# A two-layer graph attention on one core: the output layer's leaky step and row normalisation moved by two to three slots, half of the head evictions moved behind an exponential, and one row scaling moved from ScalarE to GpSimd

## Chip, cores and metric

The kernel runs on 1 core of a Trainium2 chip. The metric is the device time of one execution in microseconds (us), as the median of several runs; less is better. All data are float32 unless a row says otherwise.

## Reference

The program is a chain of four graph layers on x of 8 batches x 1024 nodes x 64 features, each followed by a residual and a layer normalisation. The change touches the second one alone (8 heads of a graph attention, then an output layer of the same kind):

```python
def _L1_gnn_ref(flow_x, graph, Wh, bh, W_out, b_out):
    def gat_layer(x, graph, W, b):
        h = x @ W
        s = jnp.einsum('bnd,bmd->bnm', h, h) * graph
        s = jnp.where(s == 0.0, NEG_INF, s)
        a = jax.nn.softmax(s, axis=2)
        return jnp.einsum('bnm,bmd->bnd', a, h) + b
    heads = jax.vmap(lambda W, b: gat_layer(flow_x, graph, W, b))(Wh, bh)
    H, B, N, D = heads.shape
    cat = jnp.moveaxis(heads, 0, 2).reshape(B, N, H * D)
    x = jax.nn.leaky_relu(cat, negative_slope=0.01)
    out = gat_layer(x, graph, W_out, b_out)
    return jax.nn.leaky_relu(out, negative_slope=0.01)
...
x = _layernorm(x + _L1_gnn_ref(x, adj, L1_gnn_Wh, L1_gnn_bh, L1_gnn_W_out, L1_gnn_b_out), axis=-1)
```

## The kernel before

The attention stage is `multi_head_gat`. Its work is cut into **units**: one for each batch b and head h, and one for the output layer of each batch, written (b, out). A unit is 8 **tiles** of 128 rows x 1024 columns of the score matrix. The 72 units stand in one list: the eight heads of batch 0, then for each batch the heads 0, 1, 2, the output unit of the batch before, and the heads 3 to 7; at the end come (6, out), an empty place, and (7, out). In this text a head unit is written (b, h).

Every engine runs the same loop written out by hand: `for u in units: for i in range(8)`. A pass through the inner loop is called a **slot**. Four tile buffers (`SLOTS`) go round. The path of tile i of unit u is:

- TensorE, `score` (L971): two matmuls into a PSUM buffer, issued two slots ahead; it waits until the tile two before it is masked.
- VectorE, `mask` (L1264): adds the fence of the graph and takes the row's least value; it waits for the score.
- ScalarE, `exponentials` (L1101): the exponential with the row sum.
- GpSimd, `invert` (L1222): 1 / row sum.
- The scaling by it: on GpSimd (`normalise`, L1228), or on ScalarE (`normalise`, L1108) for the tiles that `BY_ACT` names; before these are tiles 3, 5 and 7. ScalarE does it one slot late, behind the next exponential.
- VectorE, `turn` (L1276): the transpose into `g_turned`, three slots late (`LAG`), behind the mask of its slot.
- TensorE, `mix` (L1002): the matmuls with the values, 256 for a unit, dealt over the slots 3 to 7 of the next unit (`TAKES`). They begin when all 8 tiles are turned and ScalarE has emptied the PSUM banks that they write.

Then, in unit u for the head unit u - 2: ScalarE's `take` (L1117, two evictions into `g_mixed`, at the top of slot 0), TensorE's `project` (L1010, slot 0, after the score), ScalarE's `add_bias` (slot 0: for each of the halves k = 0 and 1 an eviction into `g_cat`, L1126, and one into `g_below`, L1129, which carries the leaky part), TensorE's `project_out` (L1018, slot 2, which waits for `g_biased`, raised by the `g_below` evictions), ScalarE's `g_part` (L1163, slot 2) and GpSimd's addition of it to `g_h_fold` (L1244, slot 3). TensorE's next `mix` begins only when `g_part` is copied. ScalarE also copies the next unit's query (L1156, slot 1).

For an output unit u - 2 there is no `project`. TensorE's `out_rows` (L1032, L1034, slot 2) and ScalarE's copy into `g_y` (L1175, slot 2) are followed by the leaky step on VectorE (`leaky_out`, L1280), and the layer normalisation in seven steps on GpSimd (`norm`), with two row sums on VectorE between them (`reduce`, L1285). Step 0 adds x and waits for the leaky step; step 1 waits for the sum of the mean; steps 2 and 3 subtract and square; step 4 waits for the sum of the squares, 5 is the power and 6 the product.

Each unit has one more duty now and then: in the unit (b, 6) the features of the next batch are turned and folded (`fold_x`, L978; its table is `X_AT`), which also waits for `g_biased`, in slot 1. In the unit (b, 2) the hidden features of the batch before are turned (`turn_hidden`; `HIDDEN_AT`). SyncE loads a batch's features and stores `g_y` after the seventh step.

Of the kernel before, what the change touches and what calls it, by code (L numbers as in the profile page):

```python
# [737 lines left out]
def multi_head_gat(nc, bank, io, weighted, x_in, x_out):  # L738
# [9 lines left out]
    with ctx:  # L748
# [54 lines left out]
        with nc.Block() as block:  # L803
            e = setup
# [86 lines left out]
        def place(b, h):  # L891
            return units.index((b, h))

        BY_ACT = (3, 5, 7)

        def scaled(n, by_act):

# [10 lines left out]
        def value(u):  # L908
# [1 line left out]
            return h_value if h == "out" else x_value[b % 2]  # L910

        e = events(bank, "g_x_loaded g_v_loaded g_xT_ready g_x_folded g_query_ready g_query_copied g_scored g_masked "
                         "g_powered g_inverted g_scaled_pool g_scaled_act g_turned g_mixed g_taken g_cat_ready g_biased g_part_ready "
                         "g_part_copied g_hidden g_hT_ready g_hT_copied g_h_stored g_h_loaded g_o_ready g_o_copied "
                         "g_o_leaky g_norm g_reduced g_stored g_graphed")
        X_LOADS, V_LOADS = 32, 64
# [2 lines left out]
        with nc.Block() as block:  # L919
# [174 lines left out]
            def _(act):  # L1094
# [26 lines left out]
                def add_bias(u, k):  # L1121
                    act.wait_ge(e["g_cat_ready"], 2 * heads(u) + k + 1)
                    h = units[u][1]
                    if k == 0 and heads(u) >= 1:
                        act.wait_ge(e["g_part_ready"], heads(u))
                    nc.scalar.activation(cat[:, :, 2 * k:2 * k + 2, :].rearrange("p t g n -> p t (g n)"),  # L1126
                                         ps_m[:, k, :].rearrange("p (t x) -> p t x", t=NT),
                                         ACT.Identity, bias=b_head[:, h:h + 1])
                    nc.scalar.activation(below[:, :, 2 * k:2 * k + 2, :].rearrange("p t g n -> p t (g n)"),  # L1129
                                         ps_m[:, k, :].rearrange("p (t x) -> p t x", t=NT),  # L1130
                                         ACT.Relu, bias=b_below[:, h:h + 1], scale=-0.99).then_inc(e["g_biased"], 1)

                for u in range(-1, LAST + 3):
                    for i in range(NT):
                        if i == 0 and real(u - 2):
                            take(u - 2, 0)
                            take(u - 2, 1)
                        if real(u):
                            exponentials(u, i)
                        back, tile_back = (u, i - 1) if i >= 1 else (u - 1, NT - 1)  # L1140
                        if real(back) and tile_back in BY_ACT:
                            normalise(back, tile_back)
                        if i == 0 and is_head(u - 2):
                            add_bias(u - 2, 0)
                            add_bias(u - 2, 1)
                        if i == 1:
                            if u in X_AT:
                                act.wait_ge(e["g_xT_ready"], X_AT[u] + 1)
                                nc.scalar.activation(x_fold[X_AT[u] % 2][:, :], ps_m[:, BANK_X, :], ACT.Copy).then_inc(e["g_x_folded"], 1)
                            if is_head(u - 2) and not real(u):  # L1150
                                act.wait_ge(e["g_part_ready"], heads(u - 2) + 1)
                                act.wait_ge(e["g_hidden"], heads(u - 2))
                                nc.scalar.activation(part[:, :], ps_m[:, 0, :], ACT.Copy).then_inc(e["g_part_copied"], 1)
                            if real(u + 1):
                                act.wait_ge(e["g_query_ready"], index(u + 1) + 1)
                                nc.scalar.activation(query[index(u + 1) % 2][:, :].rearrange("p (r n) -> p r n", r=2), ps_m[:, 2:4, :],  # L1156
                                                     ACT.Copy).then_inc(e["g_query_copied"], 1)
                        if i == 2:
                            if is_head(u - 2) and real(u):
                                act.wait_ge(e["g_part_ready"], heads(u - 2) + 1)  # L1160
                                if heads(u - 2) >= 1:
                                    act.wait_ge(e["g_hidden"], heads(u - 2))
                                nc.scalar.activation(part[:, :], ps_m[:, 0, :], ACT.Copy).then_inc(e["g_part_copied"], 1)  # L1163
                            if u in HIDDEN_AT:
                                b = HIDDEN_AT[u]
                                act.wait_ge(e["g_hT_ready"], b + 1)
                                if b >= 1:
                                    act.wait_ge(e["g_h_stored"], 32 * b)
                                nc.scalar.activation(h_rows[:, :, :, :].rearrange("p j f c -> p (j f c)"), ps_m[:, BANK_X, :],
                                                     ACT.Copy).then_inc(e["g_hT_copied"], 1)  # L1170
                            if is_out(u - 2):
                                act.wait_ge(e["g_o_ready"], outs(u - 2) + 1)
                                if outs(u - 2) >= 1:
                                    act.wait_ge(e["g_stored"], 32 * outs(u - 2))
                                nc.scalar.activation(y[:, :, :, :].rearrange("p j f c -> p (j f c)"), ps_m[:, BANK_X, :],  # L1175
                                                     ACT.Copy).then_inc(e["g_o_copied"], 1)

            @block.gpsimd
            def _(pool):
# [47 lines left out]
                    pool.wait_ge(e["g_inverted"], n + 1)  # L1227
                    nc.gpsimd.tensor_tensor(tile[k][:, :], tile[k][:, :], row_inv[k][:, :].broadcast_to([P, N]), ALU.mult).then_inc(e["g_scaled_pool"], 1)  # L1228

                STEPS = ((), (), (), (), (0,), (), (1, 2), (3,))  # L1230
                for u in range(-1, LAST + 4):
                    for i in range(NT):
                        if real(u):
# [3 lines left out]
                        if i == 3 and is_head(u - 2):  # L1237
# [4 lines left out]
                            else:  # L1242
                                pool.wait_ge(e["g_hidden"], heads(u - 2))
                                nc.gpsimd.tensor_tensor(h_fold[b % 2][:, :], h_fold[b % 2][:, :], part[:, :], ALU.add).then_inc(e["g_hidden"], 1)  # L1244
                        if is_out(u - 2):
                            for step in STEPS[i]:
                                norm(u - 2, step)
                        if i == 2 and is_out(u - 3):
                            for step in (4, 5, 6):
                                norm(u - 3, step)  # L1250

            @block.vector
            def _(dve):
                def whole(weights):
# [32 lines left out]
                    for u in range(LAST + 4):  # L1287
                        for i in range(NT):
                            if real(u):
                                mask(u, i)  # L1290
                            if i == 3 and is_out(u - 2):
                                leaky_out(u - 2)
                            if i == 5 and is_out(u - 2):
                                reduce(u - 2, mean, y, 1)
                            if i == 1 and is_out(u - 3):
                                reduce(u - 3, var, sq, 4)
                            back, tile_back = (u, i - LAG) if i >= LAG else (u - 1, i - LAG + NT)
                            if real(back):
                                turn(back, tile_back)

                any_weights = dve.value_load(weighted[0:1, 0:1], min_val=0, max_val=1)
                with dve.If(any_weights == 1):
# [632 lines left out]
```

## Time and profile before

| what | value |
|---|---|
| median of 3 runs | 3412.09 us (3411.65 to 3414.17) |
| the profiled execution's own time | 3410.94 us |
| its span, first to last instruction | 3408.9 us |
| mean granted TensorE clock | 0.909 |
| TensorE busy, share of the span | 83% |
| VectorE busy | 73% |
| ScalarE busy | 58% |
| GpSimd busy | 54% |

The profile is one execution. PE is TensorE, PEld its weight loads, DVE VectorE, ACT ScalarE, POOL GpSimd, SP SyncE. A group of instructions is given by line of the kernel, engine and operation, written tile <- read tiles. "Idle" is the time in which an engine had nothing running before an instruction, and the releaser is what ended it. Averages over the span mix four different stages, so the stretch from 1119 to 2777 us, which is the attention stage's loop, is read by itself.

### The profile page before, as it was taken

To read this page: it belongs to the slowest core of one execution; us is meant where nothing else is said; L and a number is where in the kernel's file an instruction comes from. 1 tells how busy PE (TensorE), PEld (TensorE's weight loads), DVE (VectorE), ACT (ScalarE), POOL (GpSimd) and SP (SyncE) were. 2 spreads that over 40 slices of the span, in tenths; PEclk is the share of its full clock that TensorE was granted. 3 is DMA by queue.
4 is the path that set the end of the run, shared out by engine and by line. 5 is a ranking of instruction groups with operands and counts; after the bars stand their busy time and mean duration, and the time that the engine had idled before them with its cause. 6 is when DMAs were issued, how large, how long until landed. Compare 5 with 4: busy or idle time off the path is not lost. (4 is left out here: it accounts for less than half of the span.)

```text
span 3408.9 us, 64746 instructions
## 1 busy us (share of the span) xinstructions
PE 2825.8 (83%) x26735; PEld 1399.5 (41%) x26735; DVE 2488.1 (73%) x2756; ACT 1987.8 (58%) x2680; POOL 1835.6 (54%) x1396
## 2 busy tenths in 40 slices
PE   3776776776774899999998999999899839699998
PEld 2432433333332344444444444444444427555443
DVE  4595794894893788888888888888888621220898
ACT  0495694693791677787776877778677621130111
POOL 0395593693792566766667666676666533310000
PEclk7798888888886899999999999999999969869999
DMA  4000000000002202002020010202001030120000
GB/s 157 6 1 7 7 1 7 6 0 6 6 0 65 32 2 33 2 2 36 2 36 2 16 22 2 36 2 36 2 2 21 4 99 1 37 76 1 3 10 13
DMA packets 170360, 67.91 MB, mean 20 GB/s; under 512 B 155490, under 2 KB 164962, under 8 KB 170082
## 3 DMA queue, kind: packets, MB, share of 16 engines
q1 hardware_dynamic: 170082, 63.96, 8.9%
q8 instruction: 204, 3.34, 0.4%
q14 instruction: 74, 0.61, 0.1%
HBM read 49.26 MB, written 14.68 MB: 19 GB/s over the span
## 5 line engine op out<-in xcount | busy, mean ns | idle before, releaser
L1264 DVE CUSTOM_DVE_ANT_0 g_tile<-g_ps_s,g_fence 128x1024 f32<-128x1024 f32 x576 | 705.1, 1224 | 123.7 <-PE g_ps_s L971 43.6
L1276 DVE STREAM_TRANSPOSE g_turned<-g_tile 128x1024 f32<-128x1024 f32 x576 | 714.5, 1241 | 81.1 <-POOL g_tile L1228 44.9
L1228 POOL TENSOR_TENSOR g_tile<-g_tile,g_row_inv 128x1024 f32<-128x1024 f32 x360 | 684.5, 1901 | 28.2
L1101 ACT ACTIVATE g_tile<-g_tile,g_least 128x1024 f32<-128x1024 f32 x576 | 663.2, 1157 | 62.3 <-DVE g_least L1264 62.0
L647 POOL TENSOR_TENSOR h_weighted<-h_elu,h_coef 128x1024 f32<-128x1024 f32 x256 | 610.7, 2386 | 126.6 <-DVE h_elu L622 95.1
L971 PE MATMUL g_ps_s<-g_x_fold,g_query 64*128 64x512 f32 x2048 | 580.0, 645 | 41.7 <-DVE g_least L1264 40.6
L1222 POOL TENSOR_TENSOR g_row_inv<-g_row_sum,g_minus_one 128x1 f32<-128x1 f32 x576 | 315.8, 552 | 524.7 <-ACT g_tile L1101 524.4
L1002 PE MATMUL g_ps_m<-g_turned,g_x_value 32*64 32x256 f32 x16384 | 527.4, 384 | 34.2 <-ACT g_part L1163 28.8
L1002 PEld LDWEIGHTS g_ps_m<-g_turned,g_x_value 32*64 32x64 f32 x16384 | 343.0, 132 | 320.3 <-issue 272.4
L583 PE MATMUL h_ps_c<-h_hT_high,h_pick 128*128 128x512 f32 x512 | 250.4, 489 | 165.6 <-DVE h_gate_h L612 59.0
L622 DVE SCALAR_TENSOR_TENSOR h_elu<-h_ps_m,h_reluv 128x1024 f32<-128x1024 f32 x256 | 313.4, 1224 | 33.4 <-ACT h_ps_m L638 9.1
L1108 ACT ACTIVATE g_tile<-g_tile,g_row_inv 128x1024 f32<-128x1024 f32 x216 | 247.5, 1146 | 109.5 <-POOL g_row_inv L1222 108.8
L971 PEld LDWEIGHTS g_ps_s<-g_x_fold,g_query 64*128 64x128 f32 x2048 | 162.3, 188 | 298.0 <-issue 190.5
L583 PEld LDWEIGHTS h_ps_c<-h_hT_high,h_pick 128*128 128x128 f32 x512 | 106.9, 209 | 310.4 <-DVE h_gate_h L612 93.7
L1771 PE MATMUL k_ps_a<-k_pool_w,k_gT 128*128 128x512 f32 x512 | 230.3, 593 | 0.0
L584 PE MATMUL h_ps_c<-h_hT_rest,h_pick 128*128 128x512 f32 x512 | 227.3, 444 | 0.0
L1679 POOL TENSOR_TENSOR k_rstd<-k_var,k_minus_half 128x8 f32<-128x8 f32 x8 | 13.1, 1638 | 386.8 <-DVE k_var L1866 386.8
L1117 ACT ACTIVATE g_mixed<-g_ps_m 128x512 f32<-128x512 f32 x144 | 78.1, 594 | 218.6 <-PE g_ps_m L1002 218.6
L593 PE MATMUL h_ps_g<-h_weighted,h_collect 128*32 128x512 f32 x1024 | 160.1, 755 | 32.7 <-POOL h_weighted L647 32.4
L399 POOL TENSOR_TENSOR h_hT_rest<-h_hT,h_hT_high 128x1024 fp32r<-128x1024 f32 x4 | 13.0, 3256 | 229.3 <-ACT h_hT_high L479 229.3
L1771 PEld LDWEIGHTS k_ps_a<-k_pool_w,k_gT 128*128 128x128 f32 x512 | 92.4, 190 | 92.4 <-issue 92.3
L1010 PE MATMUL g_ps_m<-g_mixed,g_w_head 128*128 128x512 f32 x256 | 127.0, 618 | 1.2 <-ACT g_mixed L1117 1.2
(308 smaller groups left out, 4058.0 us busy)
## 6 DMA issues: line engine op xcount, KB each, us to landing
g_x_value<-x SPq DMA_DIRECT2D x32, 256.0 KB, 6.2
g_h_value<-g_hidden SPq DMA_DIRECT2D x32, 256.0 KB, 5.6
a_adj<-in_adj SPq DMA_DIRECT2D x8, 512.0 KB, 6.8
adjT<-a_adjT SPq DMA_DIRECT2D x8, 512.0 KB
h_adjT<-adjT SPq DMA_DIRECT2D x1, 4096.0 KB, 15.3
g_graph<-in_adj SPq DMA_DIRECT2D x1, 4096.0 KB
c_adjT<-adjT SPq DMA_DIRECT2D x1, 4096.0 KB, 12.9
k_adjT<-adjT SPq DMA_DIRECT2D x1, 4096.0 KB
```

What stands on the lines that cost most here:

```text
L583: nc.tensor.matmul(ps_c[i % 2][:, cols], pick[:, feature(i), :], hT_high[:, cols], start=True, stop=False)
L622: nc.vector.scalar_tensor_tensor(elu1[i % 2][:, :], ps_e[:, :], 1.0, reluv[i % 2][:, :], ALU.min, ALU.add).then_inc(f["h_elu_ready"], 1)
L647: nc.gpsimd.tensor_tensor(weighted[(j % 2) * QUADS + g][:, :], elu1[i % 2][:, :], coef[:, :], ALU.mult).then_inc(f["h_w_ready"], 1)
L971: mm = nc.tensor.matmul(ps_s[n % 2][:, r * HN:(r + 1) * HN], query[index(u) % 2][half, i * P:(i + 1) * P], score_rhs(u)[half, :], start=Tr ...
L1002: mm = nc.tensor.matmul(ps_m[k * C:(k + 1) * C, g, 0:NT * ROWS], value(u)[rows, m, :], turned[index(u) % 2][rows, m, :, :].rearrange("p t ...
L1101: nc.scalar.activation(tile[k][:, :], tile[k][:, :], ACT.Exp, bias=least[k][:, :], scale=-1.0, accum_out=row_sum[k][:, :]).then_inc(e["g_p ...
L1108: nc.scalar.activation(tile[k][:, :], tile[k][:, :], ACT.Copy, scale=row_inv[k][:, :]).then_inc(e["g_scaled_act"], 1)
L1222: nc.gpsimd.tensor_tensor(row_inv[k][:, :], row_sum[k][:, :], minus_one[:, :], ALU.pow).then_inc(e["g_inverted"], 1)
L1228: nc.gpsimd.tensor_tensor(tile[k][:, :], tile[k][:, :], row_inv[k][:, :].broadcast_to([P, N]), ALU.mult).then_inc(e["g_scaled_pool"], 1)
L1264: nc.vector.tensor_tensor_reduce(out=tile[k][:, :], in0=ps_s[n % 2][:, :], in1=fence[:, i, :], scale=1.0, scalar=-LOWEST, op0=ALU.add, op1 ...
L1276: nc.vector.transpose(turned[index(u) % 2][:, :, i, :], tile[n % SLOTS][:, :].rearrange("p (m n) -> p m n", n=ROWS)).then_inc(e["g_turned" ...
L1771: mm = nc.tensor.matmul(ps_a[w % 2][:, cols], gT[w % 2][:, q, :], pool_w[:, q, m * D // 2:(m + 1) * D // 2, :].rearrange("p d o -> p (d o) ...
```

## The change

Four things are edited, all in `multi_head_gat`:

1. `BY_ACT` is (3, 5, 6): tile 7 is scaled on GpSimd, tile 6 on ScalarE.
2. `add_bias` keeps the two `g_cat` evictions in slot 0; the two `g_below` evictions go into a new function `fall`, called in slot 1 behind that slot's exponential. A new semaphore `g_above` is raised by the former.
3. On VectorE, `turn` comes right behind the mask of its slot, and the three operations of the output layer come behind it: the leaky step in slot 5 of u - 2 (before: slot 3), the mean's sum in slot 1 of u - 3 (before: slot 5 of u - 2), the squares' sum in slot 5 of u - 3 (before: slot 1 of u - 3).
4. On GpSimd, step 0 is in slot 6 of u - 2 (before: slot 4), steps 1 and 2 in slot 2 and step 3 in slot 3 of u - 3 (before: slots 6 and 7 of u - 2), steps 4 to 6 in slot 6 of u - 3 (before: slot 2).

```diff
-        BY_ACT = (3, 5, 7)
+        BY_ACT = (3, 5, 6)
...
                     nc.scalar.activation(cat[:, :, 2 * k:2 * k + 2, :].rearrange("p t g n -> p t (g n)"),
                                          ps_m[:, k, :].rearrange("p (t x) -> p t x", t=NT),
-                                         ACT.Identity, bias=b_head[:, h:h + 1])
+                                         ACT.Identity, bias=b_head[:, h:h + 1]).then_inc(e["g_above"], 1)
+
+                def fall(u, k):
+                    h = units[u][1]
                     nc.scalar.activation(below[:, :, 2 * k:2 * k + 2, :].rearrange("p t g n -> p t (g n)"),
...
                         if i == 0 and is_head(u - 2):
                             add_bias(u - 2, 0)
                             add_bias(u - 2, 1)
+                        if i == 1 and is_head(u - 2):
+                            fall(u - 2, 0)
+                            fall(u - 2, 1)
...
-                STEPS = ((), (), (), (), (0,), (), (1, 2), (3,))
...
-                        if is_out(u - 2):
-                            for step in STEPS[i]:
-                                norm(u - 2, step)
+                        if i == 6 and is_out(u - 2):
+                            norm(u - 2, 0)
                         if i == 2 and is_out(u - 3):
-                            for step in (4, 5, 6):
-                                norm(u - 3, step)
+                            norm(u - 3, 1)
+                            norm(u - 3, 2)
+                        if i == 3 and is_out(u - 3):
+                            norm(u - 3, 3)
+                        if i == 6 and is_out(u - 3):
+                            norm(u - 3, 4)
+                            norm(u - 3, 5)
+                            norm(u - 3, 6)
...
                                 mask(u, i)
-                            if i == 3 and is_out(u - 2):
-                                leaky_out(u - 2)
-                            if i == 5 and is_out(u - 2):
-                                reduce(u - 2, mean, y, 1)
-                            if i == 1 and is_out(u - 3):
-                                reduce(u - 3, var, sq, 4)
                             back, tile_back = (u, i - LAG) if i >= LAG else (u - 1, i - LAG + NT)
                             if real(back):
                                 turn(back, tile_back)
+                            if i == 5 and is_out(u - 2):
+                                leaky_out(u - 2)
+                            if i == 1 and is_out(u - 3):
+                                reduce(u - 3, mean, y, 1)
+                            if i == 5 and is_out(u - 3):
+                                reduce(u - 3, var, sq, 4)
```

ScalarE, slots 0 to 2 of a unit whose unit before last is a head; before (L1117 is the take, L1101 an exponential, L1108 the scaling of tile 7, L1126 and L1129 the evictions, L1156 the query, L1163 `g_part`):

```order
L1117 ACTIVATE g_mixed<-g_ps_m 128x2x8x32 x2
L1101 ACTIVATE g_tile,g_row_sum<-g_tile,g_least 128x1024
L1108 ACTIVATE g_tile<-g_tile,g_row_inv 128x1024
L1126 ACTIVATE g_cat<-g_ps_m,g_b_head 128x8x64
L1129 ACTIVATE g_below<-g_ps_m,g_b_below 128x8x64
L1126 ACTIVATE g_cat<-g_ps_m,g_b_head 128x8x64
L1129 ACTIVATE g_below<-g_ps_m,g_b_below 128x8x64
L1101 ACTIVATE g_tile,g_row_sum<-g_tile,g_least 128x1024
L1156 ACTIVATE g_query<-g_ps_m 128x1024
L1101 ACTIVATE g_tile,g_row_sum<-g_tile,g_least 128x1024
L1163 ACTIVATE g_part<-g_ps_m 128x512
```

The same place in the changed kernel:

```order
L1117 ACTIVATE g_mixed<-g_ps_m 128x2x8x32 x2
L1101 ACTIVATE g_tile,g_row_sum<-g_tile,g_least 128x1024
L1126 ACTIVATE g_cat<-g_ps_m,g_b_head 128x8x64 x2
L1101 ACTIVATE g_tile,g_row_sum<-g_tile,g_least 128x1024
L1132 ACTIVATE g_below<-g_ps_m,g_b_below 128x8x64 x2
L1162 ACTIVATE g_query<-g_ps_m 128x1024
L1101 ACTIVATE g_tile,g_row_sum<-g_tile,g_least 128x1024
L1169 ACTIVATE g_part<-g_ps_m 128x512
```

One scaling has left the path from the take to the second `g_below` eviction, and one exponential has come onto it.

GpSimd, where step 0 of an output unit stands; first before (L1222 the inversion, L1228 the scaling, L1191 step 0, L1194 to L1200 steps 1 to 3):

```order
L1222 TENSOR_TENSOR g_row_inv<-g_row_sum,g_minus_one 128x1 x2
L1228 TENSOR_TENSOR g_tile<-g_tile,g_row_inv 128x1024
L1191 TENSOR_TENSOR g_y<-g_y,g_x_rows 128x512
L1222 TENSOR_TENSOR g_row_inv<-g_row_sum,g_minus_one 128x1 x2
L1228 TENSOR_TENSOR g_tile<-g_tile,g_row_inv 128x1024
L1194 TENSOR_SCALAR g_mean<-g_mean 128x8
L1197 TENSOR_TENSOR g_y<-g_y,g_mean 128x512
L1222 TENSOR_TENSOR g_row_inv<-g_row_sum,g_minus_one 128x1
L1200 TENSOR_TENSOR g_sq<-g_y 128x512
```

and in the changed kernel, from step 1 (now L1200) in slot 2 of the next unit on (L1249 the addition to `g_h_fold`, L1206 the square, L1209 to L1215 steps 4 to 6):

```order
L1200 TENSOR_SCALAR g_mean<-g_mean 128x8
L1203 TENSOR_TENSOR g_y<-g_y,g_mean 128x512
L1228 TENSOR_TENSOR g_row_inv<-g_row_sum,g_minus_one 128x1
L1249 TENSOR_TENSOR g_h_fold<-g_h_fold,g_part 128x512
L1206 TENSOR_TENSOR g_sq<-g_y 128x512
L1228 TENSOR_TENSOR g_row_inv<-g_row_sum,g_minus_one 128x1
L1234 TENSOR_TENSOR g_tile<-g_tile,g_row_inv 128x1024
L1228 TENSOR_TENSOR g_row_inv<-g_row_sum,g_minus_one 128x1 x2
L1209 TENSOR_SCALAR g_var<-g_var 128x8
L1212 TENSOR_TENSOR g_rstd<-g_var,g_minus_half 128x8
L1215 TENSOR_TENSOR g_y<-g_y,g_rstd 128x512
```

The steps have gone from one unit into the next, where the addition to `g_h_fold` shares the queue with them.

## Rows read from the trace of the kernel before

**Rows 1.** Busy time by stretch: us, PE, PEld, DVE, ACT, POOL busy (instructions), clock, DMA
```profile
2100.00:2300.00 200.00, 187.63 (x2726) 85.14 (x2708) 174.23 (x220) 153.90 (x241) 139.04 (x132) 1.00 0.11 17
...
2010.00:2020.00 10.00, 10.00 (x76) 5.46 (x76) 6.72 (x8) 5.26 (x9) 7.00 (x6) 0.66 0.00 1
...
2430.00:2440.00 10.00, 9.90 (x126) 4.46 (x127) 9.31 (x14) 5.03 (x8) 5.26 (x6) 0.71 0.01 2
```

**Rows 2.** Timeline of ScalarE: the takes; start, length, line, tiles, [idle before <- releaser]
```profile
2209.58 1.09 ACT L1117 ACTIVATE g_mixed<-g_ps_m 128x512 f32<-128x512 f32 x2 [2.78 <-PE g_ps_m L1002]
...
2234.73 1.08 ACT L1117 ACTIVATE g_mixed<-g_ps_m 128x512 f32<-128x512 f32 x2 [1.93 <-PE g_ps_m L1002]
...
2257.18 1.08 ACT L1117 ACTIVATE g_mixed<-g_ps_m 128x512 f32<-128x512 f32 x2 [0.49 <-PE g_ps_m L1002]
...
2280.47 1.08 ACT L1117 ACTIVATE g_mixed<-g_ps_m 128x512 f32<-128x512 f32 x2 [4.10 <-PE g_ps_m L1002]
...
2323.70 1.09 ACT L1117 ACTIVATE g_mixed<-g_ps_m 128x512 f32<-128x512 f32 x2 [2.78 <-PE g_ps_m L1002]
...
2345.31 1.09 ACT L1117 ACTIVATE g_mixed<-g_ps_m 128x512 f32<-128x512 f32 x2 [2.78 <-PE g_ps_m L1002]
...
2410.64 1.09 ACT L1117 ACTIVATE g_mixed<-g_ps_m 128x512 f32<-128x512 f32 x2 [2.78 <-PE g_ps_m L1002]
...
2438.49 1.09 ACT L1117 ACTIVATE g_mixed<-g_ps_m 128x512 f32<-128x512 f32 x2 [4.64 <-PE g_ps_m L1002]
```

**Rows 3.** Timeline of TensorE in the unit (6, 1)
```profile
2324.58 1.98 PE L1010 MATMUL g_ps_m<-g_mixed,g_w_head 128*128 128x512 f32 x4
...
2329.31 1.08 PE L1018 MATMUL g_ps_m<-g_cat,g_w_out 128*64 128x512 f32 x4
...
2331.18 1.13 PE L971 MATMUL g_ps_s<-g_x_fold,g_query 64*128 64x512 f32 x4
2333.06 1.55 PE L1002 MATMUL g_ps_m<-g_turned,g_x_value 32*64 32x256 f32 x48 [0.75 <-ACT g_part L1163]
```

**Rows 4.** Timeline of ScalarE in the unit (6, 1), behind the take at 2323.70
```profile
2325.80 1.14 ACT L1108 ACTIVATE g_tile<-g_tile,g_row_inv 128x1024 f32<-128x1024 f32 x1
...
2328.55 0.71 ACT L1129 ACTIVATE g_below<-g_ps_m,g_b_below 128x512 f32<-128x512 f32 x1
2329.12 1.17 ACT L1101 ACTIVATE g_tile<-g_tile,g_least 128x1024 f32<-128x1024 f32 x1
...
2332.29 0.62 ACT L1163 ACTIVATE g_part<-g_ps_m 128x512 f32<-128x512 f32 x1
```

**Rows 5.** Timeline of TensorE in the unit (5, 4), where the unit before last is (4, out)
```profile
2212.63 1.13 PE L971 MATMUL g_ps_s<-g_x_fold,g_query 64*128 64x512 f32 x4 [0.38 <-DVE g_least L1264]
...
2220.68 1.13 PE L971 MATMUL g_ps_s<-g_x_fold,g_query 64*128 64x512 f32 x4 [1.41 <-DVE g_least L1264]
...
2229.04 1.13 PE L971 MATMUL g_ps_s<-g_x_fold,g_query 64*128 64x512 f32 x4 [3.21 <-DVE g_least L1264]
```

**Rows 6.** Timeline of VectorE in the same unit
```profile
2217.41 0.69 DVE L1280 SCALAR_TENSOR_TENSOR g_y<-g_y 128x512 f32<-128x512 f32 x1 [1.93 <-ACT g_y L1175]
...
2225.77 0.69 DVE L1285 TENSOR_REDUCE g_mean<-g_y 128x8 f32<-128x512 f32 x1 [2.61 <-POOL g_y L1191]
```

**Rows 7.** Timeline of GpSimd in the unit (6, 1)
```profile
2333.57 1.90 POOL L1228 TENSOR_TENSOR g_tile<-g_tile,g_row_inv 128x1024 f32<-128x1024 f32 x1
...
2335.94 1.29 POOL L1244 TENSOR_TENSOR g_h_fold<-g_h_fold,g_part 128x512 f32<-128x512 f32 x1
```

**Rows 8.** Timeline of VectorE in the last output unit, (7, out)
```profile
2729.06 1.59 DVE L1280 SCALAR_TENSOR_TENSOR g_y<-g_y 128x512 f32<-128x512 f32 x1 [5.34 <-ACT g_y L1175]
...
2738.31 0.69 DVE L1285 TENSOR_REDUCE g_mean<-g_y 128x8 f32<-128x512 f32 x1 [2.60 <-POOL g_y L1191]
...
2748.42 0.69 DVE L1285 TENSOR_REDUCE g_var<-g_sq 128x8 f32<-128x512 f32 x1 [2.07 <-POOL g_sq L1200]
```

**Rows 9.** Timeline of TensorE behind it
```profile
2751.44 9.72 PE L1002 MATMUL g_ps_m<-g_turned,g_h_value 32*64 32x256 f32 x256 [13.59 <-DVE g_turned L1276]
```

More of the change, by code:

```diff
@@ L912, in multi_head_gat @@
         e = events(bank, "g_x_loaded g_v_loaded g_xT_ready g_x_folded g_query_ready g_query_copied g_scored g_masked "
-                         "g_powered g_inverted g_scaled_pool g_scaled_act g_turned g_mixed g_taken g_cat_ready g_biased g_part_ready "
+                         "g_powered g_inverted g_scaled_pool g_scaled_act g_turned g_mixed g_taken g_cat_ready g_above g_biased g_part_ready "
                          "g_part_copied g_hidden g_hT_ready g_hT_copied g_h_stored g_h_loaded g_o_ready g_o_copied "
```

## The prediction

> **What bounds the kernel now.** I read the busy time by stretch first [rows 1]. In the attention loop TensorE is busy for 187.6 of 200 us and VectorE for 174.2, ScalarE for 153.9, GpSimd for 139.0. So TensorE or VectorE sets the pace, or a ring of waits that goes through both. To tell which, I followed one event from unit to unit: ScalarE's take, which waits for the end of a unit's mixing [rows 2]. The reader is to see that its distances repeat. They come in five kinds: 21.61 us for a plain unit (2323.70 to 2345.31); 25.15 where the unit before last is an output unit (2209.58 to 2234.73); 22.45 for the unit behind that (to 2257.18); 23.29 for the unit with `fold_x` (to 2280.47); and one unit in nine with `turn_hidden`. The whole cycle of nine takes 201.06 (2209.58 to 2410.64), which leaves 22.1 for that last kind beside five plain units. By the order of units there are, between the first take and the end, 42 plain ones, 7 with `fold_x`, 7 with `turn_hidden`, and 6 of each output kind.
>
> A plain unit is a ring through TensorE and ScalarE. Behind the take come an exponential, the scaling of tile 7 (2325.80) and four evictions, the last at 2328.55 [rows 4]; `project_out` starts 0.76 later at 2329.31, the next score at 2331.18, and the mixing at 2333.06 after 0.75 of idling for `g_part` [rows 3], which ScalarE reached at 2332.29, behind two exponentials and the query. From there on TensorE has no gap until the mixing ends and the next take starts. So TensorE's own work in a plain unit is 21.61 - 0.75 = 20.86.
>
> In the output kind TensorE waits for masks instead, 0.38 + 1.41 + 3.21 = 5.00 us [rows 5]. The cause is VectorE, which stands 1.93 us before the leaky step and 2.61 before the mean's sum [rows 6], with the transposes and masks queued behind both.
>
> **The change, part by part.** Times are against the profiled execution (3410.94 us, 2.04 outside its span, 1.15 under the median); I subtract the sum from the median, 3412.09.
>
> *Evictions and tile 7.* I lay the new ScalarE order along the same unit. The scaling (1.04 from its start to the next instruction's) is gone from it. The first `g_cat` eviction may then start at 2325.80, the second only when both projections are done, 2324.58 + 1.98, and some 0.11 later: 2326.67. An eviction takes 0.57 (2328.55 to 2329.12), so the exponential of slot 1 starts at 2327.24; with 1.14 for it, the `g_below` evictions start at 2328.38 and 2328.95. That is 0.40 later than now, and `project_out` and the score behind it move by 0.40: the score to 2331.58, and the mixing, 1.06 behind a score where nothing holds it (the score's 1.13 [rows 3] less an overlap of 0.07), to 2332.64. Does `g_part` hold it still? Exponential, query and exponential take 3.17 now (2329.12 to 2332.29); one exponential of them already lies ahead, so ScalarE is free at 2329.52 + 2.03 = 2331.55 and waits for `project_out`, until about 2331.7. The copy needs 0.77 to the mixing: 2332.45, so TensorE's own order binds. The mixing starts at 2332.64 in place of 2333.06: **0.42 gained per unit**, 21.19 us. VectorE needs less: its mask and transpose repeat every 2.53, 20.3 per unit; it then follows the scores.
>
> Bounds per plain unit: 0.75 + 0.07 gained, if the later evictions cost nothing; 0.40 lost, if `g_part` stays as late relative to `project_out` as now. I take 0.42 for the 49 units of the plain and the `turn_hidden` kind: 20.6 us. In the `fold_x` unit TensorE waits for the `g_below` evictions in slot 1, with nothing to make up for it: 0.40 lost, 7 times: -2.8.
>
> GpSimd pays for tile 7 with a scaling of 1.90 [rows 7] in place of tile 6's, which ScalarE gets. Its busy share is lowest [rows 1] and that tile's transpose comes three slots later, so both cost nothing; without that cover it would be up to 1.9 a unit.
>
> *Output steps.* The leaky step now stands two slots behind the copy that it waits for, some 5 us; its wait of 1.93 is covered. The mean's sum has four slots behind the leaky step, the squares' sum four behind the mean's. So the 5.00 of TensorE's waits go in 6 units: 30.0 us, 25.15 becoming 20.15. VectorE's own need there is 8 x 2.53 + 0.60 = 20.9; the 0.7 too much is carried into the units behind, where it has room (20.3 in 21.19).
>
> What is late next: the squares. In the unit behind, GpSimd has in slots 2 and 3, in this order, an inversion, a scaling (1.90), steps 1 and 2, an inversion, the addition to `g_h_fold` (1.29 [rows 7]) and the square. Steps 1 to 3 have no row here; bounded by 0 and by 1.29 each, I take 2.3 for the three. Starting with slot 2's exponential, about 8 us behind the take, the square ends near 14.8; VectorE gets to its sum at 12.6 and waits 2 us. TensorE, two tiles ahead, feels some 1.3: 21.19 + 1.3 = 22.5, against 22.45 now. No gain, no loss.
>
> *The clock.* Some output units are longer than 25.15: 2410.64 to 2438.49 is 27.85 [rows 2], with a granted clock of 0.71 in it, right behind the wait for the mean; one of 0.66 lies in the unit of (3, out) [rows 1]. TensorE was at the lower of its levels (1.2 of 2.4 GHz) for a few us after its wait of 3.2. Three of the six units are such, 7 us together; with the wait gone I count these as gained, bounds 0 and 8. The Trainium skill has the same mechanism (TensorE: Matmul & The Clock Gate, "What's actually happening": the array's clock is halved after idleness and given back by activity). The trace agrees.
>
> *The end of the loop.* In (7, out) nothing else runs beside, and VectorE stands 5.34, 2.60 and 2.07 in these waits [rows 8] before its last transpose, which the last mixing waits for at 2751.44 [rows 9]. Behind the new places the leaky step comes after the copy and the squares' sum after the last transpose; I keep 0.4 of the 10.0, for a score that arrives late, and count 9.6.
>
> Sum: 20.6 - 2.8 + 30.0 + 7 + 9.6 = 64.4. **Forecast 3348 us.** SyncE's queue: the output's store waits for step 6, now some 15 us later; nothing behind it in the queue is needed within a unit. Code, matmuls and transfers are unchanged in number.
>
> **Rivals.**
> *Bare TensorE.* If `g_below` raises no wait, plain units run at 20.79: 49 x 0.40 more, and `fold_x` loses nothing: 3326. For it: TensorE arrived at `project_out` just as the eviction was done. Against it: 0.76 from eviction to matmul is seen twice.
> *Later evictions, no gain.* If `g_part` is held by slot 2's exponential, or a projection ends later than I have it, the 0.42 falls to 0: 3369.
> *Waits that only move.* If VectorE waits as long for steps 0 and 3 as for the old ones, half of the 30 and the clock's 7 stay: 3370.
> *The two engines' port.* The leaky step took 0.69, but 1.59 once [rows 8], with a GpSimd scaling at its side. In slot 5 it meets the scaling of tile 4. At 0.9 for each output unit and no slack it would be 6 x 0.9 = 5.4: 3353. The Trainium skill (SBUF — State Buffer, "SBUF: two separate sides") says that a VectorE operation with two SBUF inputs and a GpSimd operation exclude each other for a whole instruction, whichever started first; the row of 1.59 agrees. VectorE's lag has room for it, so this counts little.
> *Slower.* The `g_below` evictions now stand behind an exponential that waits for a mask of VectorE. If VectorE runs late, the eviction is late, hence `project_out`, the mixing, the scores and again VectorE. By my times the mask is done some 3.9 us before its exponential; the mechanism decides from a lag above that. It would have to cost 64.4 / 62 = 1.04 a unit to eat everything, and 1.5 a unit gives 3441. VectorE's lag behind the output steps is about 2, so I hold it for unlikely.
>
> **How the numbers follow.** The forecast has 0.60, bare TensorE 0.10, no gain from the evictions 0.12, waits that move 0.06, the port 0.08, slower 0.04. All but the last are faster by over 0.2% (7 us, about what a measurement of this kernel can tell from no change): 0.96. Of the last's 0.04, 0.01 ends within 0.2% and 0.03 slower. The range runs from the bare TensorE, 3326, to waits that move and some of the next: 3374.
>
> **What would show it.** In the changed profile: takes 21.2 apart in plain units, about 20.2 and 22.5 in the two output kinds, 23.7 with `fold_x`; no idle time before the leaky step and the mean's sum, about 2 us before the squares' sum; no wait of the mixing for `g_part`; a clock of 1.00 all through the loop; the last mixing some 9.6 us earlier relative to the take before it. The forecast is wrong if plain units stay at 21.6, or if TensorE's waits for masks reappear in them.

## The result and the profile after

The changed kernel takes **3350.38 us** (median of 4 runs, 3349.94 to 3351.29), against 3412.2 (four runs of the kernel before): a ratio of 0.9821, 95% interval 0.9805 to 0.9837. That is 1.8% faster, clear of the noise. A second measurement gave 3348.59 us and 0.982 (0.9807 to 0.9834). The forecast was 3348. The profiled execution has a span of 3347.8 us, 61.1 less than before.

The groups on the page of the changed kernel (line, engine, operation, names, shapes, count | busy us, mean ns | idle time before and what ended it):

```profile
L1274 DVE CUSTOM_DVE_ANT_0 g_tile<-g_ps_s,g_fence 128x1024 f32<-128x1024 f32 x576 | 705.2, 1224 | 161.0 <-PE g_ps_s L971 100.0
L1286 DVE STREAM_TRANSPOSE g_turned<-g_tile 128x1024 f32<-128x1024 f32 x576 | 714.5, 1241 | 14.2 <-POOL g_tile L1234 13.4
...
L971 PE MATMUL g_ps_s<-g_x_fold,g_query 64*128 64x512 f32 x2048 | 579.7, 644 | 16.2 <-DVE g_least L1274 15.1
...
L1002 PE MATMUL g_ps_m<-g_turned,g_x_value 32*64 32x256 f32 x16384 | 523.3, 382 | 0.0
```

The work is the same. What moved is the idling: the mixing of the head units (L1002) waits for nothing now, the transposes for nearly nothing, and 100 us of VectorE's idling are for TensorE's scores. TensorE's order sets the pace. The busy time by stretch of the changed kernel, where [rows 1] had 187.63 of TensorE and 174.23 of VectorE:

```profile
2100.00:2300.00 200.00, 194.67 (x2862) 88.03 (x2854) 180.09 (x226) 159.93 (x248) 144.46 (x138) 0.99 0.11 17
```

The takes, which answer to [rows 2] (timeline of ScalarE, changed kernel):

```profile
2175.19 1.09 ACT L1117 ACTIVATE g_mixed<-g_ps_m 128x512 f32<-128x512 f32 x2 [2.49 <-PE g_ps_m L1002]
...
2195.39 1.08 ACT L1117 ACTIVATE g_mixed<-g_ps_m 128x512 f32<-128x512 f32 x2 [0.89 <-PE g_ps_m L1002]
...
2217.75 1.09 ACT L1117 ACTIVATE g_mixed<-g_ps_m 128x512 f32<-128x512 f32 x2 [0.89 <-PE g_ps_m L1002]
...
2243.00 1.09 ACT L1117 ACTIVATE g_mixed<-g_ps_m 128x512 f32<-128x512 f32 x2 [3.25 <-PE g_ps_m L1002]
...
2285.21 1.08 ACT L1117 ACTIVATE g_mixed<-g_ps_m 128x512 f32<-128x512 f32 x2 [2.48 <-PE g_ps_m L1002]
...
2306.32 1.08 ACT L1117 ACTIVATE g_mixed<-g_ps_m 128x512 f32<-128x512 f32 x2 [2.49 <-PE g_ps_m L1002]
```

As distances from take to take, the output kind takes 20.20 us (was 25.15), the one behind it 22.36 (22.45), the `fold_x` unit 25.25 (23.29), a plain one 21.11 (21.61). Added up over all units of a kind in the two traces:

| kind | units | distance before -> after | gained, forecast | gained, measured |
|---|---|---|---|---|
| plain | 42 | 21.61 -> 21.11 | 17.6 | 21.3 |
| with `turn_hidden` | 7 | 22.10 -> 21.69 | 2.9 | 2.8 |
| output, with the clock's part | 6 | 158.2 -> 121.2 in all | 30.0 + 7 | 37.0 |
| behind the output kind | 6 | 22.45 -> 22.35 | 0 | 0.6 |
| with `fold_x` | 7 | 163.1 -> 175.1 in all | -2.8 | **-12.0** |
| last output unit | 1 | 40.94 -> 30.72 | 9.6 | 10.2 |

In sum 59.9; a further 1.2 came ahead of the first take and in the last units.

The plain unit in the timeline of TensorE (changed kernel; compare [rows 3], where the mixing had 0.75 in its bracket):

```profile
2286.09 1.98 PE L1010 MATMUL g_ps_m<-g_mixed,g_w_head 128*128 128x512 f32 x4
...
2291.14 1.08 PE L1018 MATMUL g_ps_m<-g_cat,g_w_out 128*64 128x512 f32 x4 [0.29 <-ACT g_below L1132]
...
2293.01 1.13 PE L971 MATMUL g_ps_s<-g_x_fold,g_query 64*128 64x512 f32 x4
2294.07 1.55 PE L1002 MATMUL g_ps_m<-g_turned,g_x_value 32*64 32x256 f32 x48
```

`project_out` starts 5.93 us after the take (before 2329.31 - 2323.70 = 5.61): 0.32 later, 0.40 was forecast. The mixing follows the score with no gap, 8.86 after the take instead of 9.36.

The `fold_x` unit is where the forecast missed. TensorE in two such units (changed kernel): first the only one of the seven that took 23.62 us, then one that took 25.25:

```profile
1832.10 1.13 PE L971 MATMUL g_ps_s<-g_x_fold,g_query 64*128 64x512 f32 x4
1835.24 0.66 PE L978 MATMUL g_ps_m<-g_ident,g_x_rows 128*128 128x128 f32 x4 [2.00 <-ACT g_below L1132]
1835.82 1.13 PE L991 MATMUL g_ps_m<-g_x_fold,g_A_table 64*128 64x512 f32 x4
1836.78 1.02 PE L971 MATMUL g_ps_s<-g_x_fold,g_query 64*128 64x512 f32 x4
...
2220.54 1.13 PE L971 MATMUL g_ps_s<-g_x_fold,g_query 64*128 64x512 f32 x4
2223.68 0.77 PE L978 MATMUL g_ps_m<-g_ident,g_x_rows 128*128 128x128 f32 x4 [2.00 <-ACT g_below L1132]
2224.38 2.08 PE L991 MATMUL g_ps_m<-g_x_fold,g_A_table 64*128 64x512 f32 x4
2226.25 1.64 PE L971 MATMUL g_ps_s<-g_x_fold,g_query 64*128 64x512 f32 x4
```

and the granted clock there (busy time by stretch; the clock is the third number from the end):

```profile
2220.00:2226.00 6.00, 4.00 (x14) 1.56 (x14) 5.54 (x7) 4.11 (x7) 4.88 (x4) 0.84 0.00 0
2226.00:2232.00 6.00, 6.00 (x66) 2.09 (x62) 3.52 (x4) 4.34 (x7) 2.84 (x3) 0.88 0.01 3
...
1835.00:1841.00 6.00, 5.76 (x40) 2.20 (x48) 4.99 (x7) 4.21 (x7) 3.33 (x3) 1.00 0.00 0
```

The idling is 2.00 us in both (1.69 before). At 2224.38 the product of the query takes 2.08 us instead of 1.13: the array ran at 1.2 GHz for a while. That costs 1.63 us (25.25 - 23.62), in 6 of 7 such units here and again in 6 of 7 in the second profile. Why one of the seven keeps the full clock behind the same wait stays open.

VectorE behind an output unit (changed kernel; compare [rows 6]), and GpSimd beside it:

```profile
2186.34 2.16 DVE L1290 SCALAR_TENSOR_TENSOR g_y<-g_y 128x512 f32<-128x512 f32 x1
...
2198.33 0.64 DVE L1295 TENSOR_REDUCE g_mean<-g_y 128x8 f32<-128x512 f32 x1
...
2210.18 0.69 DVE L1295 TENSOR_REDUCE g_var<-g_sq 128x8 f32<-128x512 f32 x1 [1.31 <-POOL g_sq L1206]
```
```profile
2186.06 1.89 POOL L1234 TENSOR_TENSOR g_tile<-g_tile,g_row_inv 128x1024 f32<-128x1024 f32 x1
```

The waits of 1.93 and 2.61 are gone and 1.31 before the squares' sum is new; about 2 was forecast. The leaky step takes 2.16 instead of 0.69: it started 0.28 after GpSimd's scaling of tile 4 and ended behind it. At the end of the loop, VectorE's last wait and the last mixing (compare [rows 8, 9]):

```profile
2691.87 0.69 DVE L1295 TENSOR_REDUCE g_var<-g_sq 128x8 f32<-128x512 f32 x1 [1.46 <-POOL g_sq L1206]
```
```profile
2690.47 9.42 PE L1002 MATMUL g_ps_m<-g_turned,g_h_value 32*64 32x256 f32 x256 [9.59 <-DVE g_turned L1286]
```

The squares' sum stands behind the last transpose and no longer ahead of the mixing.

### The profile page after: what moved, and what is told of

Same layout as the page of the kernel before. It is cut to its first block and busy times, and to the rows that moved or that the text cites. A ratio compares the mean times of both kernels' runs of the same rounds, so it can differ in the third digit from the quotient of the medians.

```text
span 3347.8 us, 64746 instructions
## 1 busy us (share of the span) xinstructions
PE 2809.4 (84%) x26735; PEld 1383.6 (41%) x26735; DVE 2487.3 (74%) x2756; ACT 2000.7 (60%) x2680; POOL 1839.9 (55%) x1396
## 5 line engine op out<-in xcount | busy, mean ns | idle before, releaser
L1101 ACT ACTIVATE g_tile<-g_tile,g_least 128x1024 f32<-128x1024 f32 x576 | 656.9, 1142 | 38.0 <-DVE g_least L1274 37.1
L1228 POOL TENSOR_TENSOR g_row_inv<-g_row_sum,g_minus_one 128x1 f32<-128x1 f32 x576 | 318.0, 555 | 463.0 <-ACT g_tile L1101 461.8
L1002 PE MATMUL g_ps_m<-g_turned,g_x_value 32*64 32x256 f32 x16384 | 523.3, 382 | 0.0
L1002 PEld LDWEIGHTS g_ps_m<-g_turned,g_x_value 32*64 32x64 f32 x16384 | 334.4, 131 | 285.5 <-issue 225.9
L1108 ACT ACTIVATE g_tile<-g_tile,g_row_inv 128x1024 f32<-128x1024 f32 x216 | 246.6, 1142 | 64.9 <-POOL g_row_inv L1228 64.9
L971 PEld LDWEIGHTS g_ps_s<-g_x_fold,g_query 64*128 64x128 f32 x2048 | 163.1, 188 | 273.2 <-DVE g_least L1274 158.7
L1117 ACT ACTIVATE g_mixed<-g_ps_m 128x512 f32<-128x512 f32 x144 | 78.2, 594 | 186.5 <-PE g_ps_m L1002 186.5
L1815 ACT ACTIVATE k_gT<-k_ps_b 128x256 f32<-128x256 f32 x64 | 24.4, 382 | 175.4 <-PE k_ps_b L1771 175.4
```

Of the source, the lines that this page charges most:

```text
L971: mm = nc.tensor.matmul(ps_s[n % 2][:, r * HN:(r + 1) * HN], query[index(u) % 2][half, i * P:(i + 1) * P], score_rhs(u)[half, :], start=Tr ...
L1002: mm = nc.tensor.matmul(ps_m[k * C:(k + 1) * C, g, 0:NT * ROWS], value(u)[rows, m, :], turned[index(u) % 2][rows, m, :, :].rearrange("p t ...
L1101: nc.scalar.activation(tile[k][:, :], tile[k][:, :], ACT.Exp, bias=least[k][:, :], scale=-1.0, accum_out=row_sum[k][:, :]).then_inc(e["g_p ...
L1108: nc.scalar.activation(tile[k][:, :], tile[k][:, :], ACT.Copy, scale=row_inv[k][:, :]).then_inc(e["g_scaled_act"], 1)
L1228: nc.gpsimd.tensor_tensor(row_inv[k][:, :], row_sum[k][:, :], minus_one[:, :], ALU.pow).then_inc(e["g_inverted"], 1)
```

## Experiments

Each kernel was measured beside the kernel before on the same chip. The first four take the change apart.

### The output layer's steps alone

The kernel before with the third and the fourth edit of the change (the `steps` and `reduce` hunks of its diff), the other two left out:

```diff
-                            if i == 3 and is_out(u - 2):
-                                leaky_out(u - 2)
...
                                 turn(back, tile_back)
+                            if i == 5 and is_out(u - 2):
+                                leaky_out(u - 2)
...
```

> The kernel before with only the output layer's steps moved (VectorE and GpSimd, edits 3 and 4). Theory (each term of the sum is its own part): plain units stay at 21.61 us between takes, units with fold_x at 23.29, the output kind falls from 25.15 to about 20.2, the one behind it rises a little above 22.45 (up to 23.0), no stretch at the lower clock is left in the output units, the last mixing comes 10 us earlier: 3412 - 37 - 10 + 3 = 3368 us. Rival (the edits need each other, as GpSimd's queue is shared): the output kind gains only half, 3390 us.

Measured: 3379.46 us (3377.7 to 3381.48), ratio 0.9907 (0.9891 to 0.9924). Plain units 21.61 and `fold_x` units 23.29, as expected; the output kind 20.40, but in two of six 22.0 with a lower clock; the unit behind it 23.58 instead of up to 23.0, and in two of six 25.2 with a lower clock. The reason for the 23.58 is in the timelines of VectorE and GpSimd:

```profile
2229.25 0.69 DVE L1289 TENSOR_REDUCE g_var<-g_sq 128x8 f32<-128x512 f32 x1 [2.73 <-POOL g_sq L1200]
```
```profile
2220.00 0.55 POOL L1222 TENSOR_TENSOR g_row_inv<-g_row_sum,g_minus_one 128x1 f32<-128x1 f32 x1 [1.96 <-ACT g_tile L1101]
...
2228.18 1.03 POOL L1200 TENSOR_TENSOR g_sq<-g_y 128x512 f32<-128x512 f32 x1
```

The square comes later than in the changed kernel because the exponential of slot 1 does (5.4 us behind the take, there 3.5): GpSimd waits 1.96 us for it at 2220.00 and has no gap from there to the square. The last output unit gave 34.73, 6.2 gained and not 10. The forecast of this run, 3368, was missed by 11 us, by the longer unit behind, by the lower clock and at the end; the rival, 3390, is as far off, and it is the 20.40 us of the output kind that speaks against it. Stretches at the lower clock were to be gone from the output units and are not. The other two edits of the change add 1.2 in the unit behind, and some 4 at the end.

### The moved evictions alone

```diff
+                def fall(u, k):
+                    h = units[u][1]
                     nc.scalar.activation(below[:, :, 2 * k:2 * k + 2, :].rearrange("p t g n -> p t (g n)"),
...
                             add_bias(u - 2, 1)
+                        if i == 1 and is_head(u - 2):
+                            fall(u - 2, 0)
+                            fall(u - 2, 1)
```

> The kernel before with only the two g_below evictions moved behind the next exponential (edit 2), tile 7 still scaled on ScalarE. Theory (the ring take - evictions - project_out - mixing sets a plain unit): project_out starts 1.14 us later, the mixing 0.7 later, so plain units are 22.3 us, fold_x units 24.4 or more, with stretches at the lower clock: slower, 3455 to 3470 us. Rival (the move is what frees VectorE's transposes, as the exponential of slot 1 comes earlier): plain units shorter than 21.61, faster than 3412.

Measured: 3433.46 us (3429.89 to 3434.96), ratio 1.0066 (1.0049 to 1.0083): slower, by 22. Plain units are 21.91. TensorE in one of them:

```profile
1322.24 1.08 PE L1018 MATMUL g_ps_m<-g_cat,g_w_out 128*64 128x512 f32 x4 [1.09 <-ACT g_below L1132]
1323.15 1.03 PE L1018 MATMUL g_ps_m<-g_below,g_w_out 128*64 128x512 f32 x4
1324.10 1.13 PE L971 MATMUL g_ps_s<-g_x_fold,g_query 64*128 64x512 f32 x4
1325.16 1.55 PE L1002 MATMUL g_ps_m<-g_turned,g_x_value 32*64 32x256 f32 x48
```

`project_out` is 1.13 us later as expected, 6.74 after the take (the take is at 1315.50). The mixing is then at 9.66, only 0.30 later than before, because its wait for `g_part` has gone; my 0.7 had kept part of it. The total forecast, 3455 to 3470, was over 20 us too high. The sign is the theory's, the rival falls.

### Tile 7 alone

```diff
-        BY_ACT = (3, 5, 7)
+        BY_ACT = (3, 5, 6)
```

> The kernel before with only BY_ACT changed (tile 7 on GpSimd, tile 6 on ScalarE). Theory: the take-to-eviction path loses 1.04 us, TensorE then has no wait left in a plain unit: 20.8 us (0.8 less), fold_x units 22.3; output units as before: 3412 - 40 - 7 = 3365 us. Rival (without the moved evictions the exponential of slot 1 is late and VectorE waits for its tile): plain units 21.2 or more, 3385 us or more.

Measured: 3363.12 us (3355.82 to 3368.2), ratio 0.9858 (0.984 to 0.9877). Plain units are 20.75, `fold_x` units 22.23. One line gives more than two thirds as much as the whole change. The output kind is 26.6 to 27.9: it keeps its waits, and all six units have a lower clock (three of six in the kernel before). TensorE there:

```profile
2187.07 1.13 PE L971 MATMUL g_ps_s<-g_x_fold,g_query 64*128 64x512 f32 x4 [1.41 <-DVE g_least L1264]
...
2195.42 2.08 PE L971 MATMUL g_ps_s<-g_x_fold,g_query 64*128 64x512 f32 x4 [3.20 <-DVE g_least L1264]
```

### The change without the moved evictions

```diff
-                        if i == 1 and is_head(u - 2):
-                            fall(u - 2, 0)
-                            fall(u - 2, 1)
```

with each `g_below` eviction back behind its `g_cat` eviction.

> The changed kernel with the g_below evictions back in slot 0 (edit 2 undone, the others kept). Theory: the wait of 0.29 us for g_below before project_out goes, plain units are 20.8 instead of 21.11; in fold_x units the evictions are some 1.2 us earlier, TensorE idles below 1 us instead of 2.00 and stays at the higher clock: 22.3 instead of 25.25. Sum 3350 - 15 - 20 = 3315 us. Rival (the moved evictions carry the gain of plain units): plain units above 21.11, slower than 3350 us.

Measured: 3317.61 us (3313.63 to 3321.09), ratio 0.9723 (0.9707 to 0.9739), 33 us below the changed kernel. Plain units are 20.75, with no wait before `project_out`; `fold_x` units are 22.25, where TensorE now idles for 0.65:

```profile
2200.08 0.66 PE L978 MATMUL g_ps_m<-g_ident,g_x_rows 128*128 128x128 f32 x4 [0.65 <-ACT g_below L1129]
...
2264.83 1.08 PE L1018 MATMUL g_ps_m<-g_cat,g_w_out 128*64 128x512 f32 x4
```

So the moved evictions are a loss inside the change: 49 x 0.36 = 17.6 in plain and `turn_hidden` units and 175.1 - 155.8 = 19.3 in `fold_x` units. That is 36.9, more than the 33 of the whole, as other kinds are longer without the move: the output kind by 3.4 in all (two of the six have a lower clock), the unit behind it by 1.1, the last two distances of the loop by 4.8.

### The `fold_x` units alone with early evictions

```diff
-                        if i == 1 and is_head(u - 2):
+                        if i == (0 if u in X_AT else 1) and is_head(u - 2):
                             fall(u - 2, 0)
                             fall(u - 2, 1)
```

> The changed kernel, with the g_below evictions back in slot 0 in the 7 fold_x units only. Theory (the lower clock in those units follows TensorE's idling of 2.00 us for g_below): idling falls below 1 us there, no stretch at 1.2 GHz is left in them, they go from 25.25 to 22.25 us as in the kernel without the moved evictions; all other units stay: 3350 - 20 = 3330 us. Rival (the clock falls there for another reason, as the long run of dense work before it): idling goes, the clock still falls, 23.9 us: 3341 us.

Measured: 3339.3 us (3334.14 to 3340.6), ratio 0.9794 (0.9778 to 0.9811). The idling before `fold_x` is 0.87, no `fold_x` unit has a lower clock, and each takes 22.48: 17.7 us less than 175.1 in all. These units decide between theory (22.25) and rival (23.9 and a lower clock). The total does not: 3330 was forecast, and 3339 is nearer to the rival's 3341. The profile is that of the fastest of the four executions, 3334.14 us; the other three, 3338 to 3341, have none. In the profile three of the six output units take 21.37 now instead of 20.20. TensorE in one, with the clock of the two stretches:

```profile
1397.22 2.00 PE L1034 MATMUL g_ps_m<-g_ident,g_mixed 128*128 128x64 f32 x16
1399.15 1.83 PE L971 MATMUL g_ps_s<-g_x_fold,g_query 64*128 64x512 f32 x4
1400.91 2.47 PE L1002 MATMUL g_ps_m<-g_turned,g_x_value 32*64 32x256 f32 x48
```
```profile
1395.80:1399.40 3.60, 3.60 (x24) 2.40 (x22) 3.17 (x5) 2.44 (x6) 3.52 (x3) 1.00 0.01 2
1399.40:1402.80 3.40, 3.40 (x44) 1.32 (x50) 3.26 (x6) 2.71 (x5) 3.32 (x4) 0.51 0.00 0
```

TensorE has no idle time there; the clock fell behind the eight small matmuls of `out_rows`. So the shorter wait keeps the clock up in the `fold_x` units, but waits are not all that moves the clock.

### The squares' sum one slot later

```diff
-                            if i == 5 and is_out(u - 3):
+                            if i == 6 and is_out(u - 3):
                                 reduce(u - 3, var, sq, 4)
...
-                        if i == 6 and is_out(u - 3):
+                        if i == 7 and is_out(u - 3):
                             norm(u - 3, 4)
```

> The changed kernel, with the squares' sum on VectorE in slot 6 of the unit u - 3 (was 5) and GpSimd's steps 4 to 6 in slot 7 (was 6). Theory (VectorE's wait of 1.31 us for the square is what makes the unit behind the output kind 22.35 us): no wait there, the unit is 21.2: 3350 - 7 = 3343 us. Rival (that unit is long because VectorE carries over the lag of the output unit): 22.2 or more, 3349 us.

Measured: 3340.7 us (3337.77 to 3347.43), ratio 0.9794 (0.9778 to 0.9811). The unit behind the output kind goes from 22.35 to 21.10, 7.5 in all: the wait was the cause, and VectorE's lag was not. The same edit on the kernel without the moved evictions:

> The changed kernel with the g_below evictions back in slot 0 in all units and the squares' sum in slot 6 (steps 4 to 6 in slot 7). Theory: plain 20.75 as without the moved evictions, the unit behind the output kind 20.9 instead of 22.54: 3317 - 9 = 3308 us. Rival (VectorE is the bound there, 8 x 2.53 + 2 x 0.6 and what it carries over): 21.8 or more, 3313 us.

Measured: 3312.4 us (3308.24 to 3315.98), ratio 0.9718 (0.9701 to 0.9734). That unit is 21.20 (was 22.54; 20.9 was forecast, 21.8 or more by the rival). The total tells less than the unit: the last two distances of the loop sum up to 52.9 us in the changed kernel, and to 58.2 and 52.5 in the two kernels with this edit.

### The square ahead of the addition

On the kernel without the moved evictions, in GpSimd's slot 3:

```diff
+                        if i == 3 and is_out(u - 3):
+                            norm(u - 3, 3)
                         if i == 3 and is_head(u - 2):
                             b, h = units[u - 2]
...
-                        if i == 3 and is_out(u - 3):
-                            norm(u - 3, 3)
```

> The changed kernel with the g_below evictions back in slot 0 and, on GpSimd in slot 3, the square ahead of the addition to g_h_fold. Theory (the square is late because of the queue ahead of it): it is ready 1.25 us earlier, VectorE waits that much less, the unit behind the output kind is 21.3 instead of 22.54: 3317 - 7 = 3310 us. Rival (the queue of the scalings, not the addition, makes it late, and the addition then holds tile 4's inversion): no change, 3317 us.

Measured: 3309.6 us (3307.79 to 3311.57), ratio 0.9708 (0.9692 to 0.9724); the unit behind the output kind 21.33. The addition ahead of the square in GpSimd's queue was what made it late.

### Both, and the change again

> The changed kernel with the g_below evictions back in slot 0, the square ahead of the addition on GpSimd, and the squares' sum in slot 6. Theory (either edit alone already takes VectorE's wait for the square away, the unit behind the output kind is at 21.2 to 21.3): no more than 1 us below the better of the two alone, 3308 us. Rival (what is left there, 0.5 us over the plain unit, is the late addition or the sum's place): 20.8 in that unit, 3305 us.

Measured: 3311.09 us (3307.17 to 3315.55), ratio 0.9706 (0.9693 to 0.972), that unit 21.19: the two edits don't add. The three best versions can't be told apart.

> The changed kernel once more, on the same chip as the one above. Theory: 3350 us, some 42 us above the other; fold_x units at 25.25 us with a lower clock behind TensorE's idling of 2.00 us, in most of the 7 but not in all. Rival (the clock's stretches in the first profile were that execution's alone): fold_x units at 23.6, 3340 us.

Measured: 3348.59 us (3347.99 to 3351.8). Six of seven `fold_x` units take 25.25 or a little more and one 23.61, as in the first profile.

## Why the prediction came out as it did

**The ring of a plain unit** was right in its links: the later `g_below` evictions hold `project_out` (0.32 us later, 0.40 forecast), and the wait for `g_part` is gone. The distance was forecast at 21.19 and is 21.11. "Bare TensorE", 20.79 in the rivals, is what the kernel without the moved evictions reaches (20.75); the changed kernel does not. "Later evictions, no gain" did not happen.

**The output steps** were right in place and size: the waits before the leaky step and the mean's sum are gone, and 37.0 was measured against 37. GpSimd's queue, worked out as what is late next, costs a wait of 1.31 us instead of 2, and the unit comes out at 22.35 against 22.5.

**The clock's 7 us in the output units** came in, but partly by luck. The prediction puts the lower clock of all three long units down to the wait of 3.2 us. In the one of [rows 1] at 2010 to 2020 the clock fell ahead of that wait, which ends only at 2027.98. TensorE was busy for all 10.00 us of that row. Its timeline there (kernel before):

```profile
2009.77 1.13 PE L971 MATMUL g_ps_s<-g_x_fold,g_query 64*128 64x512 f32 x4 [0.38 <-DVE g_least L1264]
...
2011.88 3.07 PE L1034 MATMUL g_ps_m<-g_ident,g_mixed 128*128 128x64 f32 x16
2014.87 2.08 PE L971 MATMUL g_ps_s<-g_x_fold,g_query 64*128 64x512 f32 x4
```

`out_rows` takes 3.07 us there and 2.00 at the full clock. This unit makes 1.8 of the 7.3 us (26.95 - 25.15), and no removed wait explains them. With the steps alone, so with the waits gone, two of six output units had the lower clock in the same place, and without the moved evictions one to three of six. In both profiles of the changed kernel none had it. Why stays open.

**The port** rival is half true. The leaky step took 2.16 us instead of 0.69 in all six units of the output kind, 1.5 us more each. By the Trainium skill (SBUF — State Buffer, "SBUF: two separate sides") such operations exclude each other for a whole instruction; the trace agrees. But TensorE waits only 0.39 for a mask in that unit, and its distance is the forecast one.

**What failed** is the sentence that the `fold_x` unit loses 0.40, and with it "a clock of 1.00 all through the loop". The evictions' own part was right (23.62 in the one unit at full clock, against 23.69). The cost of the clock was left out: I gave back the clock of the output units, 7 us, and didn't ask whether a longer wait would lose it elsewhere. Here the wait grew from 1.69 us, behind which no unit had a lower clock, to 2.00, and 9.8 us were lost. The last two distances of the loop have a lower clock too (0.92 and 0.83; before 0.92 and 0.71). The forecast total is close in part by luck: `fold_x` units lost 9.2 more than forecast, plain units gained 3.7 more, the other kinds and the stretches at both ends of the loop 2.3 more.

Taken apart, against the kernel before of the same chip: steps -32, tile 7 -48, moved evictions +22, in sum -58; together -62. The totals nearly add, the kinds of units do not: for the `fold_x` units tile 7 alone gives -7.4 and the moved evictions alone +13.8, in sum +6.4 where the change has +12.0; for the unit behind the output kind the three parts sum up to +3.9, and the change has -0.6. By these runs, the change carries one part that costs, the moved evictions: without them the kernel is at 3318, with the square put ahead at 3310.

## What to carry to other kernels

Follow one event of the bound ring from period to period before costing an edit: here the distances of one wait sorted the whole stage into five kinds of units, and each edit could be priced for each kind. An instruction moved behind another one pays for that one on its path, even where the moved instruction itself is cheap; a path that lost 1.04 us by one edit was given 1.14 by its neighbour. Where idle time of TensorE moves from one unit to another, price the clock at the new place too. And before a stretch at the lower clock is put down to a wait, look whether it began behind that wait.

## What the hardware showed

- TensorE's clock fell from 2.4 to 1.2 GHz at a wait of 2.00 us ahead of `fold_x` in 12 of 14 units of the changed kernel's two profiles (about 1.63 us each), and in 5 of 7 with the squares' sum in slot 6. At 1.69 us (kernel before, steps alone) or 0.65 to 0.89 (the other six profiles) in the same place it fell in none of 56. At 2.81 us, with the moved evictions alone, it fell in 3 of 7 (25.87, 26.06 and 27.25 us instead of 24.42): the length of the idling alone doesn't decide it. The wait of 3.2 us for a mask in the output units shows the same: 2 of 6 in the kernel before, 6 of 6 with tile 7 alone.
- It also fell in output units behind `out_rows`: in three units with no idle time in the record before it, in others with a wait of 0.2 to 0.4 us a few us earlier. The Trainium skill has the clock halved after idleness and given back by activity (TensorE: Matmul & The Clock Gate, "What's actually happening"). The trace agrees where TensorE waited; behind `out_rows` it shows a fall with next to no idle time, and the measurement decides. What in `out_rows` brings it about stays open: no run changed those matmuls.
- A VectorE operation of 0.69 us with both inputs in SBUF took 2.16 us when it began 0.28 us after a GpSimd scaling of 1.89 us had. GpSimd's scaling took 2.39 instead of 1.89 in five of the six units of the output kind in the kernel before, where it began 0.05 us second (2217.46, with the leaky step at 2217.41).
